# A graph-attention layer with a routed expert layer: residual stored once, accumulating scatters, expert weights split inside the loop, and a new order of steps

### Which function is being tuned?

```python
# x: (128 graphs, 128 nodes, 256); adj (128, 128); 8 experts of 256x256x256, top 2
h  = layernorm(x)
xp = einsum('mn,bnf->bmf', 2*adj/lam_max - I, h) @ Wc + bc     # lam_max: largest eigenvalue
x1 = relu(layernorm(xp)*g1 + be1) + h
x2 = layernorm(x1 + attention(x1, mask=adj>0) @ Wo + bo)*g2 + be2    # 4 heads
y  = layernorm(x2 + gelu(x2 @ W1 + b1) @ W2 + b2)*g3 + be3
x  = x + y
t  = layernorm(x)                        # tokens, 16384 x 256
probs = softmax(t @ router_w.T); the two best experts, weights scaled to sum 1
out = x + t + sum over the two chosen e of weight_e * (gelu(t @ w1[e] + b1[e]) @ w2[e] + b2[e])
```

### Which lines change?

- Rows in memory: the row of either choice is now 258 values (weight, token, identity); the residual, the slot of the second choice and `partial` go. The residual x + t is written once per tick, straight to the output, and both choices are added to it by scatters that accumulate in memory.
- The two passes run as one sequence of 144 blocks (`two_passes`); at the border GpSimd waits for the scatters of pass 0. The blank ends of pass 1 are written during pass 0.
- The expert weights are loaded and split in the ticks, one piece of 128 columns of either matrix per tick, and the blank rows behind the table are written there as well, in place of the setup. The setup keeps five split jobs, each with its own stage, and places the bias splits and the statistics of group 0 at fixed squarings.
- All engines get a new order of steps in `tick`, with other PSUM banks and other distances between the steps of a group: on TensorE one group goes from `m0` to `m7` (before: `m1` to `m5`).

```diff
+def two_passes(eng, count, depth, tick, step):
+    assert count % step == 0 and depth <= step
+    for k in range(2):
+        for u in range(k * count, k * count + step):
+            tick(Group(eng, u), None)
+        with eng.Fori(k * count + step, (k + 1) * count - 1, step) as i:
+            cache = {}
+            for u in range(step):
+                tick(Group(eng, u, i, cache), k)
+    for u in range(2 * count, 2 * count + depth - 1):
+        tick(Group(eng, u), None)
...
-        m_w1 = sb("m_w1", [P, E * 2 * KC * D], F16)
-        m_w2 = sb("m_w2", [P, E * 2 * KC * D], F16)
+        m_w = sb("m_w", [P, 2, 2, E * KC * D], F16)
+        piece = sb("piece", [P, 2, P])
...
 # SyncE, tick
+                if m4.active(NG):
+                    at = piece_rows(m4)
+                    if m5.active(NG):
+                        sp.wait_ge(piece_lo, m5.n(1))
+                    expert_piece(m4, at)
...
+                if m7.active(NG):
+                    row = m7.n(0, T)
+                    sp.wait_ge(r_ready, m7.n(1))
+                    sp.dma_start(out_v[:, ds(row, T), :], res[:, :, :]).then_inc(res_stored, 16)
...
 # GpSimd, expert passes
-                            pool.indirect_dma_start(
-                                out=(partial, out_rows)[k], in_=y_out[b.off % NY][:, j, :], in_offset=None,
-                                out_offset=bass.IndirectOffsetOnAxis(ap=idx[:, b.off % NROW, j:j + 1], axis=0),
-                                bounds_check=(ROWS, TOK)[k] - 1, oob_is_err=False).then_inc(y_scattered[b.off % NY], 16)
...
+                    if b.reg is None and b.off == NBLK:
+
+                        for i in range(NY):
+                            pool.wait_ge(y_scattered[i], 16 * TB * NBLK // NY)
+                    own_wait(pool, const_ready, (y_ready, b.n(1)))
+                    for j in range(TB):
+
+                        pool.indirect_dma_start(
+                            out=out_rows, in_=y_out[b.off % NY][:, j, :], in_offset=None,
+                            out_offset=bass.IndirectOffsetOnAxis(ap=idx[:, b.off % NROW, j:j + 1], axis=0),
+                            bounds_check=TOK - 1, oob_is_err=False, compute_op=ALU.add)\
+                            .then_inc(y_scattered[b.off % NY], 16)
...
 # VectorE, setup
             for i in range(SQUARINGS):
-                split_lo()
+                if i in SPLIT_AT:
+                    split_lo()
+                elif i in BIAS_AT:
+                    split_bias(BIAS_AT.index(i), (BO, B2, BC)[BIAS_AT.index(i)])
+                elif i in FIRST_AT:
+                    first_group(FIRST_AT.index(i))
                 pe_step()
...
 # VectorE, tick and expert passes
+                if m4.active(NG):
+                    col = m4.n(0, P)
+                    dve.scalar_tensor_tensor(out=m_w[:, :, 1, ds(col, P)], in0=piece[:, :, :], scalar=WS,
+                                                 in1=m_w[:, :, 0, ds(col, P)], op0=ALU.mult, op1=ALU.subtract).then_inc(piece_lo, 1)
...
-                            last = dve.scalar_tensor_tensor(out=y[:, j], in0=y[:, j], scalar=row[:, w:w + 1],
-                                                            in1=row[:, RES:ROW1], op0=ALU.mult, op1=ALU.add)
+                        last = dve.tensor_scalar(y[:, j], y[:, j], row_in[b.off % NROW][:, j, w:w + 1], None, ALU.mult)
...
 # TensorE, tick: the order of the steps after
+                m7: logits   m3: project w_o   m5: f1, both halves   m1: transposes of x1
+                m2: mix_values 0   m0: mix_graph   m7: ranks   m1: q, k   m4: transposes of x2, first half
+                m2: turn_probs 1   m1: scores 0, 1   m4: transposes of x2, second half   m0: split_rows w_c
+                m5: project w_f2   m1: v   m6: transposes of t   m2: mix_values 1   m1: turn_probs 0
```

More of the change, by code:

```diff
@@ L124, in sem @@
             return ctx.enter_context(nc.semaphore(name))
-        slots = [nc.dram_tensor(f"choice{k}_rows", [ROWS, (ROW1, ROW2)[k]], F32, kind="Internal").ap()
-                 for k in range(2)]
-        partial = nc.dram_tensor("partial_sums", [ROWS, D], F32, kind="Internal").ap()
+        slots = [nc.dram_tensor(f"choice{k}_rows", [ROWS, ROW], F32, kind="Internal").ap() for k in range(2)]
         ident = sb("ident", [P, P])
@@ L254, in build_program @@
         EIG_DVE = 3 + SQUARINGS + SQUARINGS // NORM_EVERY
-        w_loaded = [sem(f"w_loaded{i}") for i in range(3)]
-        stage_loaded = [sem(f"stage_loaded{i}") for i in range(2)]
+        w_loaded = [sem(f"w_loaded{i}") for i in range(4)]
+        stage_loaded = [sem(f"stage_loaded{i}") for i in range(5)]
+        piece_loaded = sem("piece_loaded")
+        piece_hi = sem("piece_hi")
+        piece_lo = sem("piece_lo")
         stage_hi = sem("stage_hi")
@@ L342, in build_program @@
         y_scattered = [sem(f"y_scattered{i}") for i in range(NY)]
-        partial_loaded = [sem(f"partial_loaded{i}") for i in range(NROW)]
+        res_stored = sem("res_stored")
         mt_done = sem("mt_done")
@@ L400, in _, with piece_rows, expert_piece @@
                   .then_inc(w_loaded[2], 16)
-            sp.dma_start(m_b1[:, :], mb1.rearrange("e (c p) -> p (e c)", p=P), allow_slow_non_contiguous=True).then_inc(w_loaded[2], 16)
+            def piece_rows(g):
+                return g.n(-g.par(), P // 2), g.n(-g.par(), P // 2, DUMMY)
+            def expert_piece(g, at):
+                for i in range(2):
+                    sp.dma_start(piece[:, i], mw_rows[i][ds(at[0], P), g.par() * P:(g.par() + 1) * P])\
+                        .then_inc(piece_loaded, 16)
+                sp.dma_start(slots[g.par()][ds(at[1], P), :], blank[:, g.par()]).then_inc(pad_zeroed, 16)
@@ new lines, in tick @@
+            def tick(u):
+                m0, m2, m4, m5, m6, m7 = (u.back(k) for k in (0, 2, 4, 5, 6, 7))
+                if m0.active(NG, 1):
+                    row = m0.n(0, T)
+                    if m2.active(NG):
+                        own_wait(sp, const_ready, (stats_step[0], m2.n(0, 2, 1)), (x0_ready, m2.n(1)))
+                    sp.dma_start(x_in[:, m0.par()], x_v[:, ds(row, T), :]).then_inc(x_loaded[m0.par()], 16)
+                if m4.active(NG):
[3 more added lines that the diff above has]
+                    expert_piece(m4, at)
+                if m6.active(NG):
+                    row = m6.n(0, T)
+                    if m7.active(NG):
+                        sp.wait_ge(xn_ready, m7.n(0, 2, 2))
+                    sp.dma_start(x_res[:, :, :], x_v[:, ds(row, T), :]).then_inc(xres_loaded, 16)
+                if m7.active(NG):
+                    row = m7.n(0, T)
+                    sp.wait_ge(r_ready, m7.n(1))
+                    sp.dma_start(out_v[:, ds(row, T), :], res[:, :, :]).then_inc(res_stored, 16)
@@ L402, in _ @@
+            sp.dma_start(m_b1[:, :], mb1.rearrange("e (c p) -> p (e c)", p=P), allow_slow_non_contiguous=True).then_inc(w_loaded[3], 16)
             sp.dma_start(m_b2[:, :], mb2.rearrange("e n -> (e n)").partition_broadcast(P))\
-              .then_inc(w_loaded[2], 16)
+              .then_inc(w_loaded[3], 16)
             sp.wait_ge(const_ready, 1)
[L405 to L419, removed]
@@ L426, in _ @@
             sp.wait_ge(table_ready, 1)
[L427 to L460, removed]
@@ L463, in _ @@
+            for e in range(E):
+                blank_end(0, slice(e, e + 1))
+            sp.wait_ge(pad_zeroed, 16 * (zeroed + E))
+            two_passes(sp, NBLK, 5, moe_tick, NROW)
         @block.gpsimd
         def _(pool):
-            pool.memset(blank[:, :], 0.0)
+            pool.memset(blank[:, :, :], 0.0)
             pool.memset(ones[:, :], 1.0)
@@ L490, in _ @@
             pool.wait_ge(filled, 1)
-            pool.memset(blank[:, ID:ID + 1], float(ROWS))
-            pool.memset(blank[:, NEXT:NEXT + 1], float(ROWS))
+            for k in range(2):
+                pool.memset(blank[:, k, ID - k:ID - k + 1], float(ROWS))
             pool.affine_select(out=before_h[:, :], in_=before_h[:, :], compare_op=ALU.is_gt, fill=0.0,
@@ L510, in tick @@
             def tick(u):
[L511 to L523, removed]
+                m0, m3, m5, m6 = (u.back(k) for k in (0, 3, 5, 6))
                 if m6.active(NG):
@@ L526, in tick @@
                     scatter(m6, 2)
+                if m0.active(NG):
+                    pool.wait_ge(rinv_ready[0], m0.n(1))
+                    normalise(0).then_inc(prob_ready[0], 1)
+                if m6.active(NG):
                     scatter(m6, 3)
+                if m0.active(NG):
+                    pool.wait_ge(rinv_ready[1], m0.n(1))
+                    normalise(1).then_inc(prob_ready[1], 1)
+                if m5.active(NG):
+                    own_wait(pool, const_ready, (slot_ready, m5.n(1)))
+                    scatter(m5, 0)
@@ new lines, in _, with moe_tick @@
+            pool.wait_ge(res_stored, 16 * NG)
+            def moe_tick(u, k):
+                b = u.back(4)
```

(177 more changed lines are left out.)

982 lines of the change are left out of this document (439 added, 543 removed).

### What did one profiled run look like?

One profiled execution on the slowest core, in us unless ns is written; L12 is line 12 of the kernel. 1 busy time (PEld: TensorE's weight loads), 2 busy tenths in 40 slices (PEclk: granted clock), 3 DMA queues, 4 the chain that ended last, 5 costly groups with the idle time before them and its releaser, 6 DMA issues.

```text
span 2025.1 us, 45504 instructions
## 1 busy us (share of the span) xinstructions
PE 1827.6 (90%) x13636; PEld 1430.1 (71%) x13637; DVE 1668.8 (82%) x5312; ACT 1278.5 (63%) x3107; POOL 788.3 (39%) x665
## 2 busy tenths in 40 slices
PE   2369999999999999999999999999529999699996
PEld 1247777777777777777777777777428887588885
DVE  4358898999899999999899989987548888588886
ACT  2045777677776777677767776776316666366664
POOL 0001134323432334223432343234327666466675
PEclk9979999999999999999999999999769999899998
DMA  5701012211121112211221122111258877677773
GB/s 154 219 11 43 22 53 67 92 54 53 61 89 60 53 60 79 70 53 61 66 83 53 52 68 89 42 43 58 81 210 233 235 232 229 209 230 236 235 231 93
DMA packets 148955, 220.91 MB, mean 109 GB/s; under 512 B 20443, under 2 KB 105437, under 8 KB 148704
## 3 DMA queue, kind: packets, MB, share of 16 engines
q1 hardware_dynamic: 118624, 135.26, 24.3%
q0 software_dynamic: 30208, 84.33, 11.1%
HBM read 118.36 MB, written 105.35 MB: 110 GB/s over the span
## 4 chain that ended last, share of the span: by engine, by line
PE 86%; DVE 4%; SPq 2%; DMA 2%; issue 2%; ACT 1%; POOL 1%; DVEq 0%; ACTq 0%; POOLq 0%
PE D L1223 16%; PE D L1213 16%; PE D L1416 10%; PE D L1398 9%; PE D L1238 8%; PE D L1266 5%; PE D L1191 4%; PE D L1251 3%; PE D L1204 3%; PE D L1257 3%; PE D L1384 3%; PE D L1274 3%; PE D L1198 1%; SPq L408 1%; DVE st L789 1%
## 5 line engine op out<-in xcount | busy, mean ns | idle before, releaser
L499 POOL TENSOR_TENSOR prob<-prob,rinv 128x1024 f32<-128x1024 f32 x64 | 121.1, 1892 | 803.9 <-DVE rinv L881 748.9
L505 POOL DMA_INDIRECT choice_rows<-row_out,slot_now x256 | 262.7, 1026 | 216.5 <-DVE row_out L916 144.2
L1416 PE MATMUL D<-m_w,prob 128*128 x1728 | 221.1, 275 | 18.1 <-issue 12.3
L1213 PE MATMUL D<-w_f,hid 128*128 128x256 f32 x1024 | 226.2, 379 | 0.0
L1213 PEld LDWEIGHTS D<-w_f,hid 128*128 128x128 f32 x1024 | 194.6, 190 | 29.4
L1416 PEld LDWEIGHTS D<-m_w,prob 128*128 128x128 f16 x1728 | 156.6, 97 | 76.5 <-issue 48.4
L540 POOL DMA_INDIRECT partial_sums<-x,idx x144 | 165.2, 1147 | 111.1 <-DVE x L1148 69.4
L561 ACT ACTIVATE prob<-prob,nmx 128x128 f32<-128x128 f32 x512 | 197.6, 392 | 4.2 <-DVE nmx L855 3.5
L540 POOL DMA_INDIRECT out_dram<-x,idx x144 | 161.9, 1124 | 97.1 <-DVE x L1148 55.5
L694 ACT ACTIVATE prob<-D,m_b 128x256 f16<-128x256 f32 x288 | 121.0, 471 | 122.3 <-PE D L1398 122.3
L1223 PE MATMUL D<-x1s,w_qkv 128*128 128x512 f16 x768 | 178.3, 382 | 2.4 <-DVE x1s L816 2.4
(11 more groups left out here) (249 smaller groups left out, 4296.7 us busy)
## 6 DMA issues: line engine op xcount, KB each, us to landing
row_out<-choice_rows SPq DMA_DIRECT2D x36, 516.0 KB, 4.1
x_in<-in_x_dram SPq DMA_DIRECT2D x32, 512.0 KB, 4.3
x_res<-in_x_dram SPq DMA_DIRECT2D x32, 512.0 KB, 4.9
x<-choice_rows SPq DMA_DIRECT2D x18, 516.0 KB
row_out<-choice_rows SPq DMA_DIRECT2D x36, 258.0 KB, 2.9
row_out<-partial_sums SPq DMA_DIRECT2D x36, 256.0 KB
choice_rows<-blank SPq DMA_DIRECT2D x24, 258.0 KB
x_in<-choice_rows SPq DMA_DIRECT2D x9, 516.0 KB
```

The source lines that it names most:

```text
L499: return pool.tensor_tensor(prob[:, jj], prob[:, jj], rinv[:, jj].unsqueeze(2).to_broadcast([P, 8, P]), ALU.mult)
L505: pool.indirect_dma_start(out=slots[k], in_=row_out[:, g.par(), j, 0:slots[k].shape[1]], in_offset=None, out_offset=bass.IndirectOffsetOnA ...
L1213: last = pe.matmul(bank[:, j * D:(j + 1) * D], lhs[:, c, j * P:(j + 1) * P], w[:, c], start=False, stop=(j % 2 == 1 and c == chunks - 1))
L1416: last = pe.matmul(D2[:, b.par() * 512 + j * D:b.par() * 512 + (j + 1) * D], hS[:, b.par(), p, c, j * P:(j + 1) * P], m_w2[:, ds(e * ES + ...
```

### How fast was the old version?

| quantity | value |
|---|---|
| median of 3 runs (lowest, highest) | 2028.37 us (2026.4, 2029.24) |
| the profiled execution: time, span | 2026.87 us, 2025.1 us |
| TensorE clock, mean over the span | 0.971 of full speed |
| busy: PE, DVE, ACT, POOL | 1827.6, 1668.8, 1278.5, 788.3 us |
| chain that ended last: PE, DVE | 86%, 4% of the span |

### Faster or slower?

Run time went up by 1.7%.

The kernel after takes 2060.95 us (median of 4 runs, 2058.64 to 2063.14) against 2027.38 us before (4 runs, the earlier three among them): ratio 1.017, 95% interval 1.0147 to 1.0193. The change makes it slower, by 1.7%; forecast was 1987 us, with a range up to 2050. The profiled execution took 2061.35 us, its span is 2059.6 us.

A forecast was written before the change was run, and what follows sets the result against it. The tick loop was taken as bound by TensorE (399.81 us busy of 400). Sum: 2028 - 30 (setup) - 16 (between the passes) + 5 (filling and draining) = 1987 us, range 1955 to 2050.

The forecast's parts named there:

- Setup, 30 us to gain: Setup before the ticks: with five splits and group 0 ready beforehand, first tick's matmul at 63 us, not 92.65; 30 us gone.
- The seam between the passes, 16 us to gain: Border of the expert passes: TensorE busy 24.8 us of 40, dense 38.8; one run through both gives back about 16.
- 5 us lost in filling and draining: Tick loop: the new order spreads a group over seven ticks instead of four; filling and draining may cost 5 us more.
- I expect a dense tick to stay as long as it is.: Tick loop: same matmuls on TensorE, a little more on VectorE and ScalarE, so tick length unchanged, gains only at seams.
- The strongest way to the other side: Expert passes: accumulating scatter takes 2.0 us, GpSimd sets block at 4.6 us, kernel about 2165 us; slower overall given 0.23.

### Why was the prediction wrong?

The direction was wrong: 1987 us was forecast and faster at 0.72, and the kernel became slower, 2060.95 us. The gains came, larger than forecast; two costs outweighed them. The adding scatters made GpSimd the limit of the expert passes: with plain scatters alone put back the kernel took 65 us less. And VectorE stood 4 us at each return of its tick loop: with its ticks written out the kernel took 59 us less.

- *Setup, 30 us to gain.* Right in its mechanism, under-sized: 40.6 us. The squarings no longer wait for weight splits, and the first mixing matmul starts at 52.09 us in place of 92.65.
- *The seam between the passes, 16 us to gain, and 5 us lost in filling and draining.* The seam is nearly gone: TensorE is busy 34.0 us of the 40 at the border, 24.8 before. (The sum is a little high: 38.8 us of a dense stretch less 24.8 are 14.0, and nothing prices the other 2.) With plain scatters in the new kernel the expert stage, from the first transposition at 1498.95 to the end at 1994.0, takes 495 us against 522.6 before, 27.6 less. Filling and draining did not cost: without the long ticks the tick stage comes out some 24 us shorter than before (35.1 longer as measured, 59 of it the long ticks), half of it from dense ticks of 40.5 us in place of 41.0.
- *"I expect a dense tick to stay as long as it is."* This step failed. It was argued from busy time: the same matmuls, VectorE at 92%. It left out that VectorE's ticks are a loop of two, and that at the return of the loop VectorE may get no instructions for a while. In the kernel before 0.85 us of idle time showed there, in the kernel after 4.05 us, right ahead of the cap of the scores that TensorE waits for. TensorE stands 3.7 us on the mean once in two ticks and then runs 6 us at the lower clock (0.52 granted): ten long ticks, about 58 us. With VectorE's ticks written out, same instructions, same order, the kernel took 2002.08 us, 59 less.

  The traces show what goes with the halt: fetches of instructions, the packets of a queue of the DMA engines that the profile calls "instruction". In the kernel before and in the kernel after about five came with each turn of the loop, one of them in or just ahead of each gap. Sixty memsets put ahead of the loop in the kernel before, with the same order of steps, took away both the packets (55 to 4 between 400 and 1300) and the 0.85 us; with the steps at the head of VectorE's tick moved to the end of the tick ahead, which also moves the loop's border, there were 4 packets and no gap as well. A hundred memsets in the kernel after left both (52 packets, a gap of up to 4.3 us, 2058.54 us). So the place of the loop matters, but which places need the fetch stays open, and no run took the fetch out of the kernel after without changing its order too.

  Why a halt of 0.85 us became one of 4.05 can be read from the two traces, but no run tests it. In the kernel before VectorE has 2.1 us of work left when the branch comes, and the next turn starts 2.9 us behind the branch; in the kernel after it has 0.16 us left, and the next turn starts 4.2 us behind it. The longer fetch goes with full transfer engines: between branch and first packet other transfers keep them 75 to 94% busy at each of the ten returns after; before they stand idle in the microsecond behind the branch.

  The Trainium skill (Advanced Engine Details and Errata, Engine Queue Depths) gives VectorE's queue a depth of 8. An estimate from it: eight instructions of 0.16 us would cover 1.3 us of a return; here only the last one was still running, and no run shows the depth itself. The Trainium skill's Control Flow Timing, on the same page, puts a compare-and-branch at about 108 ns. Returns without a fetch agree with so small a price, for they show no idle time; the 4.05 us are not that of the branch. The Trainium skill (Runtime: NRT & Kernel Launch, Instruction fetch mechanics) says that a taken branch to a target outside the two pages held has to fetch it before execution goes on. The packets in the gaps agree; what is held at a time no run shows.
- *The strongest way to the other side: an adding scatter 1.75 times as long, GpSimd sets the block.* This is the larger cause of the measured outcome, named and priced too high (2.0 us and 4.6 us a block were feared): the adding instruction takes 1.574 us on the mean, the plain one before took 1.147 (1.37 times as long), and GpSimd, back to back at 3.72 us a block, sets the pace in place of TensorE at 3.36. With the scatters overwriting instead of adding, all else the same, the kernel took 1995.85 us, 65 less; with half the bytes in each adding row it took 2065.31, no less. The step that failed: the sum has no term for the adding at all, though its text says that no row prices it. With 2.9 us of 3.36 taken by plain scatters, an instruction only 1.2 times as long was enough to make GpSimd the limit.

Each of the two costs alone decided the sign: without either, the kernel was faster than before by 1.0 to 1.4%, though only the kernel with written-out ticks still computes the whole sum.

### What carries over to other kernels?

An operation of a new kind on an engine at 80 to 90% of the pace is to be priced first, alone, and judged by how little it may lengthen. A loop's return can hold an engine for some microseconds: look for idle time once per turn in which the engine waits for nothing that the profile shows ("issue" in its waits), and for packets of the instruction queue beside it. Writing the loop out removed the halt here; in the kernel before, so did moving the loop by 60 instructions. Until it is removed, nothing that another engine waits for should stand right behind a return.

### What did the runs show of the hardware?

- An adding indirect scatter of 128 rows takes GpSimd 1.56 us against 0.98 for a plain one in the same kernel, whether the rows have 512 bytes or 1 KB. In 200 us of the passes its queue moved 15,382 packets for 108 instructions (142 each), the plain one 5,817 for 121 (48 each).
- The return of VectorE's tick loop costs 3.6 to 4.5 us of idle time in the kernel after and its variants with the same order, 0.85 us before, and none where the instruction queue brings nothing at the return (4 packets between 400 and 1300 in place of 52 to 55): with 60 memsets ahead of the loop of the kernel before, and with the loop cut at another place. The first instruction of the next turn came 1.9 to 2.0 us after the packet in the gap had started, in the kernel before (451.5 to 453.36) and after (438.6 to 440.61) alike. The 39 ticks written out showed no such gap.
